# Attention and mixture-of-experts layer: one unrolled program in place of three blocks, with another way of dispatching rows and writing the padding

### What does this kernel compute?

```python
x = x + xcond(_layernorm(x), ctx, ctx, tau, delta, Wq, ...)   # 16 heads, 64 keys per batch
f = _layernorm(x).reshape(-1, 512)
shared = _silu(f @ sh_up_w + sh_up_b) @ sh_down_w + sh_down_b
scores = softmax(f @ gate_w.T)                                # 8 experts
topk_w, topk_i = top_k(scores, 2)
topk_w = topk_w / (topk_w.sum(-1) + 1e-20)
y = sum over the two experts: topk_w * (_silu(f @ up_w[e] + up_b[e]) @ down_w[e] + down_b[e])
out = x + y + shared
```

### Which lines change?

All stages stand in one block and every loop is unrolled in Python, so that no barrier lies between them and addresses are constants. The head of the shared stage (two row turns, two up products) is placed in the last iteration of attention and behind it. Rows are loaded once for the shared expert, the first 14 in pairs by SyncE into 8 front and 6 ring buffers, the rest by GpSimd into the ring, and the scatters read the same buffers (before, TensorE's and GpSimd's copies were apart). The zero rows are written over all of `sorted_rows` by 26 plain stores from SyncE's queue, one in each attention iteration from the third on; the scatters of padding and the computation of their positions are gone. The softmax of the routing takes fewer steps. The broadcast load of the down biases moves to shared tile 16. The load of the first slot is issued by SyncE at shared tile 29, once everything is scattered.

```diff
-        zero_row = keep(ROW)
-        pad_pos = keep(PADS, I32)
+RING, FRONT = 6, 8
+FILLS = 13
+FILL = SLOTS // FILLS
+        def row_buf(n):
+            return front_rows[:, n, :] if n < FRONT else ring_rows[:, (n - FRONT) % RING, :]
+        def reload_row(eng, n):
+            eng.dma_start(row_buf(n)[:, 0:D], xrows[n, :, D:XROW]).then_inc(ring_loaded[(n - FRONT) % RING], 16)
...
 # SyncE, attention
+                for n in range(TILES + 1):
...
+                    if n == TILES - 1:
+                        sp.wait_ge(scores_done, TILES)
+                        sp.wait_ge(q_mm, TILES)
+                        sp.wait_ge(ln1_done, TILES)
+                        sp.wait_ge(xlo_done, TILES)
+                        for k in range(2):
+                            sp.wait_ge(xrow_stored[k], 16 * 2)
+                        load_pair(sp, 0)
...
+                    f = n - 2
+                    if 0 <= f < 2 * FILLS:
+                        if f == 0:
+                            sp.wait_ge(consts_ready, 8)
+                        u, s = f % 2, f // 2 * FILL
+                        sp.dma_start(sorted_rows[s * SB:(s + FILL) * SB, :].rearrange(
+                            "(s u p) c -> p u s c", u=2, p=P)[:, u],
+                            zero_rows[u].unsqueeze(1).to_broadcast([P, FILL, ROW])).then_inc(filled, 16)
 # SyncE, shared expert
+                for n in range(TILES):
+                    m = n + 4
+                    if n % 2 == 0 and m < FRONT + RING:
+                        for k in range(2):
+                            sp.wait_ge(xrow_stored[k], 16 * (m // 2 + 1))
+                        load_pair(sp, m)
...
+                    sp.wait_ge(y_done, n + 1)
+                    sp.dma_start(out[n * P:(n + 1) * P, :], yout[:, n % 2, :]).then_inc(y_stored[n % 2], 16)
...
+                    if n == TILES - 3:
+                        sp.wait_ge(turned, TILES)
+                        wait_all_scattered(sp)
+                        load_slot(sp, 0)
+                for n in range(1, SLOTS):
+                    load_slot(sp, n)
 # GpSimd, dispatch
-                            load(i, xrows[bass.ds(b * TI + t + 1, 1), :, D:XROW].rearrange("o p n -> p (o n)"))
...
-                        if last:
-                            pool.wait_ge(pads_placed, 1)
-                            for i in range(2 * t, min(2 * t + 2, PADS)):
...
-                                pool.indirect_dma_start(
-                                    out=sorted_rows[:, :],
...
-                                    in_=zero_row, in_offset=None).then_inc(pads_scattered, 16)
+                pool.wait_ge(routed, 1)
+                pool.wait_ge(filled, 16 * 2 * FILLS)
+                for k in range(2):
+                    pool.wait_ge(xrow_stored[k], 16 * TILES // 2)
+                for n in range(TILES):
+                    row = row_buf(n)
+                    wait_row(pool, n)
+                    pool.tensor_copy(row[:, D:RBUF].bitcast(I32), meta[:, n, :].bitcast(I32)).then_inc(meta_copied, 1)
+                    pool.wait_ge(meta_copied, n + 1)
+                    done = front_scattered if n < FRONT else ring_scattered[(n - FRONT) % RING]
+                    for k in range(TOPK):
+                        pool.indirect_dma_start(
+                            out=sorted_rows[:, :],
+                            out_offset=bass.IndirectOffsetOnAxis(ap=row[:, ROW + k:ROW + k + 1].bitcast(U32), axis=0),
+                            in_=row[:, 0:ROW], in_offset=None).then_inc(done, 16)
+                    m = n + 4
+                    if FRONT + RING <= m < TILES:
+                        wait_scattered(pool, m - RING)
+                        pool.wait_ge(turned, m - RING + 1)
+                        reload_row(pool, m)
 # TensorE, between attention and the shared tiles
+                    if n == TILES - 1:
+                        pe.wait_ge(sub_done, TILES)
+                        row_turn(0)
+                        row_turn(1)
...
+                n_turn(TILES - 2)
+                project_o(TILES - 1)
+                gate_product(TILES - 2)
+                shared_up(0)
+                shared_up(1)
+                n_turn(TILES - 1)
+                gate_product(TILES - 1)
+                pe.wait_ge(logits_ready, TILES)
+                for n in range(TILES):
+                    if 2 <= n + 1 < TILES:
+                        shared_up(n + 1)
+                    if n + 2 < TILES:
+                        row_turn(n + 2)
...
+                    shared_down(n)
```

More of the change, by code:

```diff
@@ L80, in build_program @@
         FFN0 = PLACES * PLACE_W
-        ARENA = 51620
+        ARENA = 52200
         arena = sb("arena", [P, ARENA])
-        small = sb("small", [P, 1300])
+        small = sb("small", [P, 760])
         cuts = {"small": 0}
@@ L196, in build_program @@
[L196 to L203, removed]
@@ L213, in build_program @@
+        wbias = estage
+        shid = eT.rearrange("p i h k t -> p (i h k t)").bitcast(F32).rearrange("p (m t) -> p m t", m=KB)
+        shl = cut(arena, "hid", 2 * KB * SB, F16).rearrange("p (i h k t) -> p i h k t", i=2, h=2, k=KB)
+        assert cuts["hid"] <= cuts["ffn"] and cuts["out"] <= OUT0 + (2 + NX1) * D
         cuts["rt"] = (PLACES - 2) * PLACE_W
@@ L217, in rt @@
             return v.rearrange("p (a c) -> p a c", a=a) if c > 1 else v
-        assert cuts["ffn"] <= ARENA, cuts["ffn"]
-        def parts(row):
-            return row[:, 0:D].bitcast(F16).rearrange("p (h n) -> p h n", h=2)
+        N_IOTA = SLOTS + TILES + E
+        iota_i = rt(1, N_IOTA).rearrange("p a c -> p (a c)").bitcast(I32)
+        iota_f = rt(1, N_IOTA).rearrange("p a c -> p (a c)")
+        slot_f, thresholds, ranks_f = (iota_f[:, 0:SLOTS], iota_f[:, SLOTS:SLOTS + TILES],
+                                       iota_f[:, SLOTS + TILES:N_IOTA])
+        before = rt(1, P, F16).rearrange("p a c -> p (a c)")
+        ones_m = rt(1, P, F16).rearrange("p a c -> p (a c)")
+        picks16 = rt(dt=F16)
+        shifted, masked, scratch8, expd = rt(), rt(), rt(), rt()
+        first_hot, second_hot, places_f = rt(), rt(), rt()
+        PAD_T, PAD_E = TILES // 2, E // 2
+        sums = [rt(PAD_T + TILES), rt(PAD_T + TILES)]
+        totals_pad = rt(PAD_T + TILES)
+        top, second, w_first, w_second, total, found = (rt(c=1) for _ in range(6))
+        pos_f = rt(c=1)
+        counts = rt(E, TILES)
+        used_count_pad, starts = rt(2, PAD_E + E), rt(2, E)
+        used_count = used_count_pad[:, :, PAD_E:]
+        used, count = used_count[:, 0, :], used_count[:, 1, :]
+        ends = [rt(2, PAD_E + E), rt(2, PAD_E + E)]
+        base = rt(E, 1)
+        slot_ge = rt(SLOTS, E)
+        slot_sum = rt(SLOTS, 1)
+        assert cuts["rt"] <= FFN0
         psum = ctx.enter_context(nc.psum_tensor("psum", [P, 8, 512], F32))
@@ L313, in there @@
-        def there(first, last, t):
-            return not (first and t < 0) and not (last and t >= TB)
+        consts2, iotas_ready, picked, prefix_done, shifted_done, second_done, exps_done, routed, slots_placed = (
+            sem("consts2"), sem("iotas_ready"), sem("picked"), sem("prefix_done"), sem("shifted_done"),
+            sem("second_done"), sem("exps_done"), sem("routed"), sem("slots_placed"))
+        route_step, downb_loaded, meta_copied = sem("route_step"), sem("downb_loaded"), sem("meta_copied")
@@ new lines, in build_program @@
+        y_stored = s2("y_stored")
+        estage_loaded = s2("estage_loaded")
+        est_hi, est_split, est_scaled, est_split_first = (
+            sem("est_hi"), sem("est_split"), sem("est_scaled"), sem("est_split_first"))
+        sT_landed = s2("sT_landed")
+        meta_landed = [sem(f"meta_landed{i}") for i in range(NMETA)]
+        sup_done, ssilu_done, shi_done, shid_split = (
+            sem("sup_done"), sem("ssilu_done"), sem("shi_done"), sem("shid_split"))
+        sdown_done, sy_done, bias_weighted, added = (
+            sem("sdown_done"), sem("sy_done"), sem("bias_weighted"), sem("added"))
@@ L365, in batch @@
[L365 to L388, removed]
@@ new lines, in row_turned, with shared_silu @@
+                def row_turned(m):
+                    act.wait_ge(turned, m + 1)
+                    if m >= 2:
+                        act.wait_ge(up_done, m - 1)
+                    act.activation(eT[:, m % 2], eturn16_ps[m % 2], ACT.Copy).then_inc(eT_ready, 1)
+                def shared_silu(m):
+                    act.wait_ge(up_done, m + 1)
+                    if m >= 1:
+                        act.wait_ge(hidden_split, m)
+                    for k in range(KB):
+                        cols = slice(k * P, (k + 1) * P)
+                        ins = act.activation(hid[:, cols], up_ps[m % 2][:, cols], ACT.Silu,
+                                             bias=upb[:, k:k + 1], scale=1.0 / WSCALE)
+                    ins.then_inc(silu_done, 1)
@@ new lines, in silu @@
+                def silu(n, place):
```

(123 more changed lines are left out.)

1312 lines of the change are left out of this document (541 added, 771 removed).

### What does the profiler show before the change?

The page is one execution under the profiler, slowest core; times in us unless marked ns, Lnnn a source line. Parts: engine busy times, 40 slices in busy tenths (PEclk is TensorE's granted clock), DMA queues, the critical chain, the costliest instruction groups (busy, mean ns, idle before and its releaser), DMA issues. The chain is left out here.

```text
span 1125.9 us, 24360 instructions
## 1 busy us (share of the span) xinstructions
PE 1000.9 (89%) x8570; PEld 663.8 (59%) x8570; DVE 607.0 (54%) x1101; ACT 533.8 (47%) x918; POOL 482.5 (43%) x412
## 2 busy tenths in 40 slices
PE   3889999998999986599999940999999999999995
PEld 2445566565655554367777730776676666666663
DVE  6838998897989676266444420333333333333332
ACT  2358878886887765354545410232333233323221
POOL 3235565665666554225555662133223223323322
PEclk9989999999999998699999985899999999999998
DMA  9002323332332222468999974566666666666654
GB/s 323 33 1 94 123 96 114 121 109 89 116 111 104 95 85 85 160 197 308 357 350 364 354 275 109 97 97 107 106 99 107 105 108 102 102 112 96 107 87 56
DMA packets 154538, 159.37 MB, mean 142 GB/s; under 512 B 100163, under 2 KB 100678, under 8 KB 154310
## 3 DMA queue, kind: packets, MB, share of 16 engines
q1 hardware_dynamic: 132576, 106.36, 31.4%
q0 software_dynamic: 20032, 50.25, 21.2%
q10 hardware_dynamic: 1830, 1.36, 0.4%
HBM read 69.95 MB, written 67.54 MB: 122 GB/s over the span
## 5 line engine op out<-in xcount | busy, mean ns | idle before, releaser
L329 PE MATMUL psum<-arena 128*128 128x256 f16 (+2 forms) x3576 | 589.7, 326 | 42.4 <-DMA arena<-sorted_rows 42.2
L329 PEld LDWEIGHTS psum<-arena 128*128 (+1 forms) x3576 | 349.6, 99 | 258.2 <-issue 51.1
L1460 POOL DMA_INDIRECT out<-arena x78 | 121.0, 1551 | 310.5 <-DVE arena L1490 310.2
L321 PE MATMUL psum<-small,arena 128*128 128x128 f16 x1536 | 114.4, 226 | 59.0 <-POOL arena L552 19.3
L1476 DVE CAST arena<-arena 128x512 f16<-128x512 f32 x78 | 33.3, 427 | 207.2 <-ACT arena L1434 207.2
L321 PEld LDWEIGHTS psum<-small,arena 128*128 128x128 f16 x1536 | 93.0, 101 | 82.4 <-issue 34.1
L1434 ACT ACTIVATE arena<-psum,small 128x256 f32<-128x256 f32 x156 | 65.4, 470 | 159.0 <-PE psum L329 159.0
L1445 ACT ACTIVATE arena<-arena 128x512 f32 x78 | 56.2, 722 | 172.6 <-DVE arena L1490 172.6
L557 POOL TENSOR_TENSOR arena<-arena 128x1024 f16<-128x1024 f32 x32 | 68.1, 2128 | 98.5 <-ACT arena L459 98.5
L1490 DVE SCALAR_TENSOR_TENSOR arena<-psum,arena 128x512 f32<-128x512 f32 x78 | 58.5, 751 | 95.9 <-PE psum L329 92.2
L992 PEld LDWEIGHTS psum<-arena 128*128 128x128 f16 x1536 | 89.7, 97 | 7.1
(11 more groups left out here) (161 smaller groups left out, 1172.7 us busy)
## 6 DMA issues: line engine op xcount, KB each, us to landing
arena<-in_ffn_w SPq DMA_DIRECT2D x72, 256.0 KB, 3.3
xrows<-arena SPq DMA_DIRECT2D x32, 512.0 KB, 2.6
arena<-xrows SPq DMA_DIRECT2D x64, 256.0 KB, 5.9
arena<-in_x SPq DMA_DIRECT2D x57, 256.0 KB, 3.0
arena<-xrows POOLq DMA_DIRECT2D x32, 256.0 KB, 5.9
out<-arena SPq DMA_DIRECT2D x32, 256.0 KB, 5.5
arena<-in_down_b SPq DMA_DIRECT2D x1, 2304.0 KB, 13.0
arena<-in_x SPq DMA_DIRECT2D x2, 1024.0 KB, 8.8
```

The costliest lines, as they stand in the source:

```text
L321: last = eng.transpose(dst[:, h, k, :], src_hi_lo[:, h, k * P:(k + 1) * P], ident)
L329: last = eng.matmul(dst, lhs(a, k), rhs(c, k), start=(n == 0), stop=(n == 3 * KB - 1))
L1460: pool.indirect_dma_start(out=out[:, :], out_offset=bass.IndirectOffsetOnAxis(ap=slot_meta[:, n % NMETA, u, 0:1].bitcast(U32), axis=0), in ...
```

### What were the times without the change?

| what | us |
|---|---|
| median of 3 runs | 1125.93 (1122.96 to 1129.18) |
| profiled execution, its time | 1127.47 |
| its span | 1125.9 |
| TensorE matmul busy | 1000.9 (89%) |
| VectorE, ScalarE, GpSimd busy | 607.0, 533.8, 482.5 |
| mean DMA rate over the span | 142 GB/s |
| the transposing load of the first slot, in the chain of waits | 5.91 |

### What was expected?

TensorE was taken to bound the kernel except at the two stage boundaries. Returns of 39 us (sorted rows), 4 (half-clock restart), 14 (first boundary) and 1 (attention loop edges) sum to 58 us, giving 1068 us, range 1052 to 1092.

### What happened to the run time?

The edit saved 5.2% of the run time.

The changed kernel takes 1067.77 us (median of 4 runs, 1066.63 to 1073.81) against 1126.36 us before; the ratio is 0.9484, with a 95% interval of 0.9447 to 0.9521.

A forecast was written before the change was run, and what follows sets the result against it.

The forecast's parts named there:

- Wait for sorted rows: Second stage boundary: of TensorE's 42.2 us wait for the first sorted rows, 39 us were expected back.
- Padding scatters: GpSimd's dispatch in the shared stage: taking out 14 scatters of 1.28 us removes 18 us.
- the dispatch keeps 5.2 us a tile: Shared stage, DMA staying full: dispatch ends 15 us after shared work, 20 us of the gap remain, about 1087 us.
- First boundary: Between attention and shared stage: about 12.5 us idle in 20; 14 us back with the drained edge around it.
- Restart at half clock: TensorE after the wait for sorted rows: 5.87 us of work ran at clock 0.52; 4 us back.
- Attention: Loop edges in the attention stage: 1 us back.
- Matrix work of the shared stage goes through undisturbed: TensorE, busy 20.00 of 20 us inside the shared stage: the matrix work itself stays, as do the 39 routed slots.

### Why the forecast of the time came true, and which of its steps did not

**Main cause.** TensorE's wait of 42.2 us for the first sorted rows is gone, and 1.3 us for the second slot are left: 40.9 of the 61.0 us between the two profiled spans. The reason is the dispatch on GpSimd. It had ended its issue 24.7 us after the shared expert's work (686.61 against 661.94 us) and now ends 32 us before it: it starts 29.5 us earlier and takes 129.2 us in place of 174.8 us. On the way from the old kernel to the new one this wait was 42.2 us, 40.7 with the loops unrolled, 24.3 with the padding scatters replaced by zero stores during attention, 15.3 with the idle semaphore increments taken out as well, 7.5 in the changed kernel with a barrier and the first load put back at this place alone, and 1.3 in the changed kernel. Barrier and first load were the small part; that cut kernel took 1076.9 us against 1067.8. The step from 15.3 to 7.5 holds all that no run took apart: the single loading of rows into 14 buffers and the open first boundary.

**Wait for sorted rows: forecast 39 us back, measured 40.9.** Right, with a pace that was too cautious. I gave a dispatched tile 3.9 us; it took 2.99 us, and 3.49 us with a ring reload. My 3.9 held the old gap of 0.82 us between copy and first scatter, but the change also drops an increment of 0.54 us in it, which I had not seen, and a reload in every tile, which the first tiles don't have.

**Padding scatters, counted at 18 us.** With the fill moved into attention in the old three-block kernel, the wait fell by 16.4 us and the time by 16.1 us, from 1119.4 to 1103.3. The 21 MB of zero stores cost attention 0.1 us from its first to its thirtieth tile.

**If the DMA engines are full, the dispatch keeps 5.2 us a tile (given as the way to 1087 us).** Wrong in its mechanism. With 256 KB copied from HBM to HBM in every tile, as many bytes as the dropped load had, a dispatched tile took only the copy's issue longer (3.57 and 4.12 us), at 399 GB/s and without waiting for a transfer. In the old kernel, unrolled and filled, an increment that nobody waits for took 0.54 us a tile between copy and scatter. With it gone, GpSimd still waited 38 us in 32 tiles on its three row buffers, loaded one tile ahead; without these waits its 151.4 us would be 3.55 us a tile, the pace of the changed kernel with a reload. Removing the increments on GpSimd, VectorE and SyncE took that kernel from 1103.3 to 1090.7 us.

**First boundary: forecast 14 us back.** Right in mechanism and near in size. From the last attention tile to the end of the shared expert the changed kernel takes 5.6 us less although it has a stall of 7.0 us there (below), so some 12.6 us came back. With a barrier there again and the head of the shared stage behind it, the changed kernel took 15.9 us longer (1083.7 us), so the shorter routing computation is not what brought the gain.

**Restart at half clock: forecast 4 us back.** This term was too large. All that follows the wait took 421.8 us before and 420.3 after, 1.5 us less. The forecast was read from one 10 us stretch with 5.87 us of work at clock 0.52, and half of that is 3 at most, so 4 was too large even on its own row.

**Attention: forecast 1 us back.** This step failed. VectorE's addition of the last attention tile starts 13.0 us earlier. From the first tile to the thirtieth VectorE's additions are 11.0 us closer. Unrolling alone gave 5.9 us of that (346.0 to 340.1); the loop's back edge is most of it, with 16.4 us between two tiles that are otherwise 12.0 us apart. Taking the increments out of the unrolled and filled kernel gave 4.8 us (340.2 to 335.4). The rest of the 13.0 lies for the most part in the last two tiles, which took 24.7 us before and 23.0 after, but vary by up to 3.6 us between executions of the same attention code. I had looked at TensorE's few waits there and took the stage for one that can't get shorter.

**Matrix work of the shared stage goes through undisturbed.** This step failed too. The one load of 2304 KB for the down biases, now at shared tile 16, kept an expert-weight load behind it for 12.9 us; ScalarE waited 9.1 us for that and TensorE 5.0 us for ScalarE, and one tile took 12.73 us in place of 5.72. Split into nine loads, the kernel took 1059.9 us, 7.9 less.

The forecast of 1068 us thus met the 1067.8 us because its errors cancelled: some 12 us too little from attention against 7 to 8 us of a stall that it did not see and 2.5 us too much from the clock. That the sum was right is luck in this part, and shows less than the two terms that hold alone, the sorted rows and the first boundary.

What stays open: how the pace of the dispatch divides between the number of row buffers and how early they are loaded, since no run changed one of the two alone; and what fills some 8 us between the last scatter and the first load where the dispatch ends last. The runs' shares are also not exactly additive: the cuts were measured in the changed kernel, the fill and the increments in the old one.

### What carries over to other kernels?

When one engine waits for another's whole output, compare four times before blaming the barrier: when the producer issues its last transfer, when that lands, when the consumer's first load starts, and when the consumer would be free. Give a producer that shares the DMA engines with others buffers loaded several tiles ahead, and split large loads that share a queue with small ones that somebody needs soon. An engine that takes its instructions in order hands a late load on to work that does not need it; read its waits, not the mean DMA rate.

### What did the runs show of the hardware?

**An increment that nothing waits for is not free.** It cost GpSimd 0.54 us (gap of 0.82 against 0.28 us). On VectorE the idle time before the second step of the layer-norm statistics was 3.8 us over 26 tiles with it and 0.9 us over 25 without, 0.11 us each.

**A tenth of a microsecond decides which of two engines is slowed.** In each attention tile VectorE and GpSimd start an elementwise operation with two SBUF inputs at nearly the same time. Groups of VectorE and GpSimd from 100 to 400 us (busy us, mean ns), first in the unrolled and filled kernel, then in the same without increments:

```profile
L791 DVE SCALAR_TENSOR_TENSOR arena<-arena 128x512 f16<-128x512 f32 x25 | 37.2, 1488 | 0.0
...
L590 POOL TENSOR_TENSOR arena<-arena 128x512 f16<-128x512 f32 x25 | 28.9, 1155 | 35.1 <-ACT arena L530 35.1
```

```profile
L791 DVE SCALAR_TENSOR_TENSOR arena<-arena 128x512 f16<-128x512 f32 x26 | 17.2, 663 | 0.0
...
L590 POOL TENSOR_TENSOR arena<-arena 128x512 f16<-128x512 f32 x26 | 41.4, 1591 | 48.6 <-ACT arena L530 48.6
```

With the increments GpSimd starts 0.1 us ahead (306.72 against 306.82 us in one tile) and VectorE takes 1.60 us in such a tile, 1.49 us on average. Without them both start at the same time (303.03 us in one tile), VectorE takes 0.66 us, and GpSimd 0.44 us more than before, of which its next operation gives 0.27 us back. VectorE is the busier engine there, so the change of order helps. The Trainium skill, page "GPSIMD Engine Reference", section "Specifications", says that GpSimd shares its SBUF interfaces with VectorE and that they contend when a VectorE instruction has two SBUF inputs; the trace agrees, with 1488 and 663 ns for the same instruction.

**Queues are served apart.** In the changed kernel a load behind the 2304 KB load in SyncE's own queue took 12.9 us to land, while the three loads of the same 256 KB that GpSimd issued meanwhile (557.79, 563.50 and 569.22 us) took 5.1, 9.1 and 6.5 us. The Trainium skill, page "DMA: Bandwidth & Descriptors", section "Queues, rings and completion order", says that each DMA engine "round-robins between the queue rows it has work for"; this case agrees in so far as GpSimd's queue went on next to SyncE's full one, at most somewhat slower than its median of 6.4 us.

**Behind the last scatter there is time in which nothing moves.** Between GpSimd's last scatter and the first load behind it lay 11.5 us before the change and 10.2 us in both filled kernels, against 3.2 us of barrier where the dispatch had long been done. The scatters themselves had landed after 1.8 us of these 11.5 and 10.2 us, and the DMA engines then stood still; the traces don't show what the rest is.
